# Time-mixing step: transposes of the inverse stages read PSUM, a new order of the step's work on each engine, and one pass for the four mixing deltas

### Which function is being tuned?

```python
xx = xprev - x
mix = jnp.tanh((x + xx * time_maa_x) @ time_maa_w1.T).reshape(B, T, 4, -1)
deltas = jnp.einsum('btfd,fcd->fbtc', mix, time_maa_w2)
xrg, xwa, xk, xv = x[None] + xx[None] * (time_maa + deltas)
r, k, v = xrg @ receptance.T, xk @ key_w.T, xv @ value.T     # and the low-rank projections
...
def step(S, inp):                                            # 16 heads of 32, over T = 4096
    r_, w_, k_, v_, kk_, b_ = inp
    sab = jnp.einsum('bhvk,bhk->bhv', S, kk_)
    S = S * jnp.exp(w_)[:, :, None, :] + sab[..., None] * b_[:, :, None, :] + v_[..., None] * k_[:, :, None, :]
    y = jnp.einsum('bhvk,bhk->bhv', S, r_)
    return (S, y)
...
out = (yn + bonus).reshape(B, T, C) * g
return out @ output.T
# behind it: layer norm, balanced assignment to 8 experts, and their two matmuls (512 -> 2048 -> 512)
```

### What was edited?

The transpose of a pass waits for the pass on TensorE and reads PSUM. ScalarE's copy of S1 to S8 waits for that transpose, and the next pass waits for the copy as well as for GpSimd. The delta matmuls of all four `f` are issued together, behind all of the value projection, where the fourth had come later. The rest of the diff gives the blocks of each engine names and calls them in another order; no operation is added or left out.

```diff
             def lerp_of(f):
-                if f == 3:
-                    e.wait_ge(pe.sem, pe["A.delta3"])
...
             def turn_rest(k):
...
-                e.wait_ge(act.sem, act[f"C.S{k}"])
-                e.transpose(chunks(grow), rest_of(got["ew"])).then_inc(dve.sem, dve.step(f"C.t{k}"))
+                e.wait_ge(pe.sem, pe[f"C.S{k}"])
+                e.transpose(chunks(grow), rest_of(both_banks)).then_inc(dve.sem, dve.step(f"C.t{k}"))
...
             def inverse_of(k):
-                e.wait_ge(pe.sem, pe[f"C.S{k}"])
+                if k == 16:
+                    e.wait_ge(pe.sem, pe[f"C.S{k}"])
+                else:
+                    e.wait_ge(dve.sem, dve[f"C.t{k}"])
...
             def inverse_stage(k, half):
...
                     else:
+                        e.wait_ge(act.sem, act[f"C.S{k // 2}"])
                         e.wait_ge(pool.sem, pool[f"C.b{k // 2}"])
...
+            def deltas():
+                for f in range(4):
                     clear(e, f"delta{f}")
                 e.wait_ge(act.sem, act["A.mix"])
-                delta_of(0, 1, 2).then_inc(pe.sem, pe.step("A.delta"))
+                delta_of(0, 1, 2, 3).then_inc(pe.sem, pe.step("A.delta"))
```

More of the change, by code:

```diff
@@ L255, in time_mix @@
         DVE_STEPS = (
[8 rows of a table removed]
-            "B.y5.3 A.scan A.b A.k2 C.rows1 C.shrunk1 C.state1").split()
[8 rows of a table added]
+            "C.state1").split()
         ACT_STEPS = (
-            "A.carried A.x B.ek3 C.S1 A.mix B.ek012 D.squares B.eq D.lnv N.lnv D.rstd N.rstd B.v C.S2 A.hid_g A.hid_w A.hid_a "
-            "D.affine0 D.affine1 D.affine2 D.affine3 A.hid_kkk A.hid_mk C.S4 A.exp_z A.tail A.k C.S8 A.tna A.tnma "
-            "A.thmk C.S16 A.sq N.xn B.e0 B.decay_end B.shrink C.u0 A.lp A.lns N.ln2 A.rs N.rs2 C.y0 C.u1 A.decayed A.r C.y1").split()
+            "A.carried A.x D.squares B.ek3 C.S1 A.mix B.v B.ek012 B.eq D.lnv N.lnv D.rstd N.rstd C.S2 D.affine0 D.affine1 "
+            "D.affine2 D.affine3 C.S4 A.hid_g A.hid_w A.hid_a C.S8 A.hid_kkk A.hid_mk C.S16 A.k A.exp_z A.tail A.tna A.tnma "
+            "A.thmk A.sq N.xn B.e0 B.decay_end B.shrink C.u0 A.lp A.lns N.ln2 A.rs N.rs2 C.y0 C.u1 A.decayed A.r C.y1").split()
         POOL_STEPS = (
-            "B.rk B.qu C.b1 B.qy C.faded0 C.b2 C.b4 C.b8 B.e1 A.lt B.us C.faded1 B.ys").split()
+            "B.rk C.b1 B.qu C.b2 B.qy C.b4 C.faded0 C.b8 B.e1 A.lt B.us C.faded1 B.ys").split()
         PE_STEPS = (
-            "A.x D.centre C.S1 A.mix A.scored D.var A.delta D.gate B.value C.S2 B.bonus A.gate1 A.low_wa A.delta3 B.u0 "
-            "B.u1 A.low_k C.S4 B.u2 A.key B.u3 A.decay C.S8 B.u4 B.u5 A.low2 C.S16 B.y0 B.y1 A.sums C.z0 B.y2 "
-            "B.y3 C.u0 C.y0 D.out B.y5 B.y4 C.z1 C.u1 A.recept C.y1").split()
+            "A.x C.S1 D.centre A.mix B.value A.scored A.delta D.var C.S2 D.gate A.gate1 B.bonus A.low_wa C.S4 B.u0 B.u1 "
+            "A.low_k C.S8 C.S16 B.u2 A.key B.u3 A.decay B.u4 B.u5 A.low2 B.y0 B.y1 A.sums C.z0 B.y2 B.y3 C.u0 C.y0 D.out "
+            "B.y5 B.y4 C.z1 C.u1 A.recept C.y1").split()
         BANK = Banks(psum, [
@@ L436, in state_of, with rates @@
                 e.tensor_tensor(col(state), col(grown), col(faded), ALU.add).then_inc(dve.sem, dve.step(f"C.state{c}"))
+            def rates():
+                e.wait_ge(pe.sem, pe["A.scored"])
+                e.wait_ge(act.old, act.ago("N.rs2"))
+                if "A.rated" in dve.was:
+                    e.wait_ge(rated_sems[(turn - 1) % SETS], 16 * B)
+                e.scalar_tensor_tensor(rated[:, :], BANK["rated"][:, 0:E], xn_rows[:, C:C + 1], offset[:, :],
+                                       ALU.mult, ALU.add).then_inc(dve.sem, dve.step("A.rated"))
@@ new lines, in normed_of, with bonus_of @@
+            def normed_of():
+                if "D.acc" in dve.was:
+                    e.wait_ge(out_sems[(turn - 1) % SETS], 16 * B)
+                e.wait_ge(act.sem, act["D.rstd"])
+                e.tensor_tensor(col(mixed), col(BANK["centre"]), col(rstd), ALU.mult).then_inc(dve.sem, dve.step("D.normed"))
+            def bonus_of():
+                e.wait_ge(act.sem, act["B.v"])
+                e.wait_ge(pe.sem, pe["B.bonus"])
+                e.tensor_tensor(col(bonuses[(turn - 1) % SETS]), col(BANK["bonus"]), col(v), ALU.mult).then_inc(
+                    dve.sem, dve.step("B.bonus"))
@@ new lines, in gated_of, with row_stats @@
+            def gated_of():
+                e.wait_ge(act.sem, act[f"D.affine{G - 1}"])
+                e.tensor_tensor(col(mixed), col(mixed), col(bonuses[(turn - 3) % SETS]), ALU.add).then_inc(
+                    dve.sem, dve.step("D.bonus"))
+                e.wait_ge(dve.sem, dve["D.bonus"])
+                e.wait_ge(pe.sem, pe["D.gate"])
+                e.tensor_tensor(col(mixed), col(mixed), col(BANK["gate"]), ALU.mult).then_inc(dve.sem, dve.step("D.gated"))
+            def row_stats():
+                e.wait_ge(rows_sems[(turn - 1) % SETS], 16 * B)
+                e.bn_stats(stats[:, :], x_rows[:, :]).then_inc(dve.sem, dve.step("N.stats"))
+                e.wait_ge(dve.sem, dve["N.stats"])
+                e.bn_aggr(mv[:, :], stats[:, :]).then_inc(dve.sem, dve.step("N.mv"))
@@ new lines, in turn_sum, with turn_keys @@
+            def turn_sum():
+                e.wait_ge(dve.sem, dve["B.u5.3"])
+                if c_was:
+                    e.wait_ge(pe.old, pe.ago("C.S16"))
+                e.transpose(sum_of(out["ew"]), chunks(raw_of(0))).then_inc(dve.sem, dve.step("B.ub"))
+            def turn_keys():
+                if c_was:
+                    e.wait_ge(pe.old, pe.ago("C.y1"))
+                e.wait_ge(act.sem, act["B.v"])
+                e.transpose(col(out["vT"]), col(v)).then_inc(dve.sem, dve.step("B.vT"))
+                e.wait_ge(dve.sem, dve["B.kk3"])
+                e.transpose(chunks(out["kT"]), key_units(1, 3)).then_inc(dve.sem, dve.step("B.kT"))
+                e.transpose(chunks(out["bT"]), key_units(0, 3)).then_inc(dve.sem, dve.step("B.bT"))
@@ new lines, in floor_decay, with added_out, unit_keys @@
+            def floor_decay():
+                e.wait_ge(act.sem, act["A.exp_z"])
+                e.tensor_scalar(col(e1), col(e1), float(np.exp(-FLOOR)), None, ALU.min).then_inc(dve.sem, dve.step("A.min"))
+            def added_out():
+                e.wait_ge(base_sems[(turn - 1) % SETS], 16 * B)
+                e.wait_ge(pe.sem, pe["D.out"])
+                e.tensor_tensor(col(acc), col(BANK["out"]), col(base), ALU.add).then_inc(dve.sem, dve.step("D.acc"))
+            def unit_keys():
+                if Bs:
+                    e.wait_ge(pool.sem, pool["B.us"])
+                e.wait_ge(act.sem, act["A.rs"])
+                e.scalar_tensor_tensor(col(kkn), col(rs), 1e12 * 0.5 ** 0.5, col(BANK["key"]), ALU.min, ALU.mult).then_inc(
+                    dve.sem, dve.step("A.kkn"))
@@ new lines, in summed_decay @@
+            def summed_decay():
+                if Bs:
+                    e.wait_ge(act.sem, act["B.decay_end"])
+                    e.wait_ge(dve.sem, dve["B.dk0"])
+                e.wait_ge(act.sem, act["A.lp"])
+                e.tensor_tensor_scan(col(csum), wt["restart"][:, :], col(lp), 0.0, ALU.mult, ALU.add).then_inc(
+                    dve.sem, dve.step("A.scan"))
+                e.wait_ge(act.sem, act["A.tna"])
+                e.wait_ge(dve.sem, dve["A.kkn"])
+                if Bs:
+                    e.wait_ge(dve.sem, dve["B.kb0"])
+                e.scalar_tensor_tensor(col(b), col(tna), -1.0, col(kkn), ALU.add, ALU.mult).then_inc(dve.sem, dve.step("A.b"))
@@ L438, in on_vector, with scaled_keys @@
+            def scaled_keys():
+                if Bs:
+                    e.wait_ge(dve.sem, dve["B.kk0"])
+                    e.wait_ge(pool.sem, pool["B.rk"])
+                e.wait_ge(dve.sem, dve["A.fk"])
+                e.wait_ge(act.sem, act["A.decayed"])
+                e.tensor_tensor(col(k2), col(k), col(tail), ALU.mult).then_inc(dve.sem, dve.step("A.k2"))
             enter(e, dve, "dve", turn)
@@ L450, in on_vector @@
                 key_span(3)
+            if Cs:
+                turn_rest(1)
+            if Bs:
                 key_span(2)
[L452 to L457, removed]
                 key_span(1)
                 key_span(0)
+            if Ns:
+                row_stats()
+            if Bs:
                 make_keys(3)
             if A:
[L462 to L478, removed]
+                rates()
             if Bs:
@@ L482, in on_vector @@
                 make_keys(0)
[L483 to L493, removed]
+            if A:
+                lerp_of(0)
             if Cs:
                 turn_rest(2)
+            if D:
+                normed_of()
+            if A:
+                lerp_of(1)
+            if Bs:
+                bonus_of()
+            if D:
+                gated_of()
+            if Cs:
+                turn_rest(4)
             if A:
@@ L501, in on_vector @@
```

(237 more changed lines are left out.)

195 lines of the change are left out of this document (69 added, 126 removed), and 16 rows, old and new, of the table DVE_STEPS.

### Where does the old version spend its time?

How to read it: one execution, slowest core, us unless ns; L and a number is a source line. 1 busy time by engine, 2 the same in 40 slices (tenths; PEclk the granted TensorE clock), 3 DMA queues, 4 the chain that set the end, 5 groups by cost and what they waited for, 6 DMA issues and landing times. The chain is left out here.

```text
span 6631.5 us, 244569 instructions
## 1 busy us (share of the span) xinstructions
PE 5824.3 (88%) x111176; PEld 4057.1 (61%) x111176; DVE 3675.6 (55%) x9004; ACT 1990.0 (30%) x3595; POOL 1312.2 (20%) x1156
## 2 busy tenths in 40 slices
PE   6888888888888888888888888887399999999999
PEld 5676666677666676667667766666244444444443
DVE  5676667666676667667666767665423223322400
ACT  3343333333333334334343443333000000000000
POOL 1222222221222222222121222122202202211210
PEclk8899999988999899989998999898599999999999
DMA  1000000000000000000000000000211211121120
GB/s 57 19 16 16 21 17 16 19 19 16 18 21 16 16 22 16 16 20 19 16 18 20 16 18 21 16 16 14 92 32 59 91 58 64 60 91 45 65 70 13
DMA packets 108640, 211.12 MB, mean 32 GB/s; under 512 B 25552, under 2 KB 26704, under 8 KB 107088
## 3 DMA queue, kind: packets, MB, share of 16 engines
q1 hardware_dynamic: 92240, 144.91, 7.5%
q0 software_dynamic: 15360, 50.48, 2.3%
HBM read 144.60 MB, written 50.72 MB: 29 GB/s over the span
## 5 line engine op out<-in xcount | busy, mean ns | idle before, releaser
L387 DVE COPY_PREDICATED time_raw<-time_known,w_bank 128x96 f32<-128x96 int32 (+6 forms) x3072 | 826.6, 274 | 787.8 <-PE w_bank L894 701.9
L1662 PE MATMUL moe_bank<-moe_w,moe_hidden 128*128 128x512 f32 x2048 | 928.7, 596 | 0.0
L1649 PE MATMUL moe_bank<-moe_hT,moe_w 128*128 128x512 f32 x2048 | 924.5, 594 | 0.8 <-DVE moe_hT L1549 0.8
L879 PE MATMUL w_bank<-time_ew,time_grow 32*32 32x64 f32 x32768 | 482.9, 243 | 334.0 <-POOL time_grow L783 310.0
L1649 PEld LDWEIGHTS moe_bank<-moe_hT,moe_w 128*128 128x128 f32 x2048 | 386.7, 191 | 472.1 <-issue 470.9
L879 PEld LDWEIGHTS w_bank<-time_ew,time_grow 32*32 32x32 f32 x32768 | 395.8, 120 | 456.4 <-issue 429.7
L1570 ACT ACTIVATE moe_hidden<-moe_bank,moe_b 128x512 f32<-128x512 f32 x256 | 175.9, 687 | 1628.1 <-PE moe_bank L1649 1628.1
L1662 PEld LDWEIGHTS moe_bank<-moe_w,moe_hidden 128*128 128x128 f32 x2048 | 379.4, 190 | 429.5 <-issue 428.1
L783 POOL TENSOR_TENSOR time_grow<-time_eye,time_grow 128x512 f32<-128x512 f32 x256 | 323.0, 1262 | 1580.9 <-DVE time_grow L415 1580.9
L894 PE MATMUL w_bank<-time_keys,time_queries_u 32*32 32x160 f32 x8192 | 378.3, 317 | 121.7 <-DVE time_mixed L493 113.3
L894 PE MATMUL w_bank<-time_keys,time_queries_y 32*32 32x160 f32 x8192 | 407.1, 344 | 16.9 <-DVE time_mixed L553 12.1
(11 more groups left out here) (226 smaller groups left out, 9689.3 us busy)
## 6 DMA issues: line engine op xcount, KB each, us to landing
moe_w<-in_w SPq DMA_DIRECT2D x64, 1024.0 KB, 7.5
mid_xn<-time_xn_rows SPq DMA_DIRECT2D x128, 129.0 KB, 2.6
time_x_rows<-in_x SPq DMA_DIRECT2D x128, 128.0 KB, 2.6
time_base<-in_x SPq DMA_DIRECT2D x128, 128.0 KB, 3.1
mid_acc<-time_mixed SPq DMA_DIRECT2D x128, 128.0 KB, 2.7
mid_scores<-time_rated SPq DMA_DIRECT2D x128, 2.0 KB, 1.7
moe_b<-in_b SPq DMA_DIRECT2D x8, 256.0 KB, 11.6
time_receptance<-in_w_receptance SPq DMA_DIRECT2D x1, 1024.0 KB, 4.9
```

The costliest lines, as they stand in the source:

```text
L387: e.copy_predicated(by_raw[:, "uy".index(q), n0:n1, :, 0:8 * j + 8], known[:, "uy".index(q), :, :, mine].to_broadcast([P, n1 - n0, 2, 8 * ...
L879: mm = e.matmul(both_banks[to, n * 2 * N + taken.start:n * 2 * N + taken.stop], by[rows, blk(n)], got["ew"][rows, n * 2 * N + taken.start: ...
L1649: got = e.matmul(up[now % 3][:, :], w1[:, g * F + k * P:g * F + (k + 1) * P], hT[x % 2][:, g * CAP + half * HALF:g * CAP + (half + 1) * HA ...
L1662: got = e.matmul(down[t][:, :], hidden[now % 4][:, t * P:(t + 1) * P], tile(w2, k), start=k == 0, stop=k == FC - 1)
```

### How fast was the old version?

| what | before |
|---|---|
| time, median of 3 runs | 6649.87 us (6649.55 to 6651.34) |
| the profiled execution's own time | 6633.48 us |
| its span | 6631.5 us |
| PE, DVE, ACT, POOL busy over the span | 88%, 55%, 30%, 20% |
| 1700 to 3700 us (mixer): PE, DVE busy, granted clock | 1725.15 us, 1357.81 us, 0.91 |
| 4900 to 6630 us (experts): PE busy, granted clock | 1715.90 us, 1.00 |
| `time_grow` subtraction on POOL (L783), mean of one | 1262 ns |

### What did the forecast say?

TensorE was taken to bound the mixer; savings of 7.7, 1.1 and 1.6 us a turn (10.4), less 3.7 for new waits, left 6.7 over about 64 turns, or 430 us: 6220 us predicted, range 6090 to 6400.

### Faster or slower?

New time over old: 0.9307, so faster.

The time fell from 6649.71 to 6187.71 us (medians of 4 runs each): a ratio of 0.9307, with a 95% interval of 0.929 to 0.9323. The prediction was 6220 us.

What follows compares the result with a forecast made beforehand.

Steps and rivals of the forecast that it cites:

- TensorE bounds the mixer, and three waits of 7.7 us a turn go: Mixer, TensorE busy 1725 of 2000 us: waits for GpSimd's subtraction (4.7 us), gated product (1.8) and squares (1.2) can go.
- half of the key projection, `key[0:2]`, covers the chain from S8 to S16: Inverse passes on TensorE: key[0:2] is left to cover the chain from S8 to S16; no separate size given.
- The fourth delta in the same pass saves 1.1 us a turn: Delta matmuls on TensorE: the fourth, 1.15 us by itself, costs almost nothing in one pass; 1.1 us a turn saved.
- The clock gives back 1.6 us a turn: 48 score matmuls behind the long wait, 3.42 us against 1.81 later: TensorE's clock, lowered after idling, gives back 1.6 us.
- New waits take 3.7 us a turn, about 1 us of it for `rated`: Mixer: deltas wait about 1 us for rated's bank; gate1, S4 and S16 stand close behind operands; 3.7 us a turn allowed.
- VectorE is nearly full in the first third: First third of a mixer turn: VectorE, nearly full, now does all key products ahead of lerp0; no separate size given.
- The strongest way to a slower kernel: VectorE limits the first half, lerp0 late by six key products, waits return, clock falls: about 6700 us; chance of slower 0.04.
- The forecast of 6.7 us a turn: Mixer: 10.4 us a turn that can go, less 3.7 us of new waits; 430 us over about 64 turns.

### Why was the prediction right, and where two of its terms were not?

The main cause: an inverse pass hands over to the next through a chain of transpose and subtraction, and the change makes this chain short and also lets it start at once. It needs both halves. With the new order alone, and the transposes still behind ScalarE's copy, the kernel took 6564.0 us, 1.4% under the kernel before on that chip. With the transposes out of PSUM alone, in the old order, it took 6691.95 us, 0.4% over it. Together they gave 6187.71 us, 6.9% less. In the old order the transposes stood behind score masks and the gated product on VectorE, so an earlier operand was of no use (TensorE's wait ahead of S16 stayed 3.7 us). In the new order VectorE comes to them in time, and then a copy of up to 1.0 us in front of each holds up VectorE and all that stands behind it: with the copies first VectorE stood idle for 211.6 us in front of the transposes of 28 turns, with the direct read 46.4 us. The new order was measured as a whole; besides the moved transposes it holds the earlier squares and the later first scores, and how much each of these moves brings by itself no run shows.

Point by point:

- *TensorE bounds the mixer, and three waits of 7.7 us a turn go.* Right: 7.5 us went. In 28 turns the wait for GpSimd's subtraction fell from 131.7 to 7.2 us, and the waits for the gated product (51.5 us) and the squares (33.7 us) are gone. That half of the key projection, `key[0:2]`, covers the chain from S8 to S16 was right as well: put behind S16, it let a wait of 2.3 us a turn back in, and the kernel took 6350.24 us, a ratio of 0.9531 for 0.9307.
- *The fourth delta in the same pass saves 1.1 us a turn.* Nearly: the deltas' matmuls took 25.3 us less in 28 turns, 0.9 us a turn. The one pass stands right behind the new wait, and in 15 of the 28 turns it ran slowly, in 1.5 to 2.1 us; at 1.17 us in every turn it would have saved the 1.1 us. With the fourth delta apart again the 28 turns took 0.8 us a turn more (6228.44 us, a ratio of 0.9353 whose interval touches the changed kernel's). TensorEngine Tiling (Array Packing) in the Trainium skill (Key Properties) says that matmuls in different tiles of the array can run in parallel. The trace agrees: three deltas took 1.17 us before, and all four took 1.17 us in those turns after it in which they ran at the full clock.
- *The clock gives back 1.6 us a turn.* The term was mis-sized: it was 3.4 us. TensorE's busy time fell by 119.4 us in 28 turns for the same 46424 matmuls; less the 25.3 us of the deltas, 94.1 us are left, or 3.4 us a turn, while the granted clock rose from 0.91 to 0.96. The prediction took one group of 48 score matmuls in one turn (3.42 us at a granted clock of 0.50, then 1.81 us at 1.00) for the whole. That turn was among the slowest: over 28 turns these score matmuls gained 32.0 us, 1.1 us a turn. But the second low-rank matmuls (57.9 to 32.9 us) and low_k (50.4 to 32.4 us) gained as well; before, the former stood between the halves of S16, right behind the long wait, and the latter between the halves of S4.
- *New waits take 3.7 us a turn, about 1 us of it for `rated`.* This step failed in its size. The waits named in the prediction and two small ones fell by 8.2 us a turn, but idle time as a whole only by 2.8 us, so the new ones come to some 5.4 us: 2.3 for `rated`, 0.5 for `xf`, 0.5 for ScalarE, 1.5 more under "issue", whose cause the profile doesn't show, and the rest in small ones. Ahead of `rated` VectorE now does the transpose of S1 (0.7 us), and a key span of 128x256 elements there runs beside a GpSimd subtraction and takes 1494 ns for 392. These are the likely reasons why it comes late; with the transpose of S1 behind all key spans the span was short again, two key products were long instead, and the time stayed (6194.41 us, a ratio of 0.9299).
- *VectorE is nearly full in the first third.* Right, and by the runs it bounds that part now. With `rated` moved up on VectorE the wait for it shrank from 65.5 to 21.5 us in 28 turns, the waits for `xf`, the projections' input, grew from 14.5 to 67.3 us, and the time was 6223.7 us, a ratio of 0.9339, not faster. The strongest way to a slower kernel, VectorE's six key products ahead of lerp0, was thus real in kind; it took back part of the gain and not all.

The forecast of 6.7 us a turn against 7.1 measured owes its closeness to luck: two misses nearly cancel, 1.8 us too little for the clock and 1.7 us too little for the new waits. Over 64 turns, 7.1 us are 453 of the 462 us.

### What carries over to other kernels?

Shortening a dependency chain pays only where each engine in it comes to its link in time; look up where the operation stands in its engine's fixed row before pricing the shorter chain, and price order and chain as one change. Behind a wait of TensorE count the slow matmuls of every group that follows, over many turns, and not those of one group in one turn. Where an engine is full, a wait for one of its results is a symptom: moving that result up moves the wait to the next one.

### What did the runs show of the hardware?

- VectorE and GpSimd hold each other up. In one turn of the changed kernel (timeline, start and us):

```profile
2002.28 2.13 DVE L363 TENSOR_TENSOR time_keys<-time_csum 128x384 f32<-128x384 f32 x3
...
2002.44 1.50 POOL L900 TENSOR_TENSOR time_grow<-time_eye,time_grow 128x512 f32<-128x512 f32 x1 [4.62 <-DVE time_grow L413]
```

  GpSimd's subtraction takes 1.50 us here and 1.27 us elsewhere, and the three key spans end 0.5 us behind it, 2.13 us for some 1.2 us of work (516, 392 and 278 ns, means; 392 is the second span's in the kernel before). The second takes 1494 ns on average, and the subtraction ends within it. SBUF — State Buffer in the Trainium skill (Who interferes with whom) says that "a DVE instruction with two SBUF inputs contends with a GpSimd instruction that reads SBUF". By the same page of the Trainium skill (Summary: rules for kernel authors), the one that comes second is blocked until the first has finished. The lengths in the trace agree. Nearly all of the 57.4 us by which VectorE's busy time grew in 28 turns lies in such operations: 30.8 us in this span, 18.4 us in the key product of 128x384 elements (1210 ns for 552) beside GpSimd's product for the queries (1574 ns for 1194), and 5.0 us in that of 128x256.
- A VectorE transpose of 128x512 fp32 costs the same out of PSUM as out of SBUF: 714 ns against 703 ns in the kernel before and 712 ns with the copies first.
- TensorE slowed after waits of 2.3 and 2.6 us. With half of the key projection put behind S16, 16 key matmuls behind a wait of 2.25 us took 3.34 us for 2.05, and the granted clock was 0.57 from 1903.25 to 1906.50 us. In the changed kernel, behind 2.58 us of waiting for `rated`, the granted clock was 0.62 of full from 2006.50 to 2010.20 us, which contain both levels (1.2 and 2.4 GHz). It was 0.50 from 2008.26 to 2010.30 us, in the two variance matmuls, which took 2.08 us. With `rated` moved up the wait was 1.16 us in one turn and the same two took 1.12 us. Over 28 turns of the changed kernel they took 1.7 to 2.1 us in all 17 turns with a wait of 2.58 us or more, and in one of the 11 others; in the other ten they took 1.1 us. The wait right in front is not all of it: with `rated` moved up no such wait was above 1.2 us, and they were still slow in 6 of 28 turns.

```profile
2006.73 1.53 PE L1092 MATMUL w_bank<-time_mix,time_maa_w 32*128 32x128 f32 x32 [2.58 <-DVE time_rated L441]
...
2008.19 2.08 PE L1147 MATMUL w_bank<-time_sq,time_head_ones 128*128 128x512 f32 x2
```

```profile
2019.86 1.17 PE L1092 MATMUL w_bank<-time_mix,time_maa_w 32*128 32x128 f32 x32 [1.16 <-DVE time_rated L441]
...
2020.96 1.12 PE L1147 MATMUL w_bank<-time_sq,time_head_ones 128*128 128x512 f32 x2
```
